# Squares and sums moved by one step, one scratch buffer shared, and the attention's Exp in two halves

**Profiler page.** How to read it: one execution, slowest core, us unless ns; L and a number is a source line. 1 busy time by engine, 2 the same in 40 slices (tenths; PEclk the granted TensorE clock), 3 DMA queues, 4 the chain that set the end, 5 groups by cost and what they waited for, 6 DMA issues and landing times. The chain is left out here.

```text
span 3367.1 us, 53624 instructions
## 1 busy us (share of the span) xinstructions
PE 3142.3 (93%) x18984; PEld 1774.3 (53%) x18984; DVE 2103.0 (62%) x6476; ACT 1706.6 (51%) x3219; POOL 560.1 (17%) x696
## 2 busy tenths in 40 slices
PE   7999999999996788998998758999999999999998
PEld 3455555555554433444344435566666666666665
DVE  3233343343346567778776648777777777777783
ACT  2243343433443366656555325666666666666662
POOL 0000000000002334434442221111111111111110
PEclk9999999999998799999999889999999999999999
DMA  5110111101100200000000030000000000001000
GB/s 191 58 54 29 56 38 48 67 32 42 60 10 14 87 9 9 7 17 15 12 13 13 10 146 23 17 23 23 23 23 26 23 23 29 29 29 29 24 25 29
DMA packets 77763, 120.81 MB, mean 36 GB/s; under 512 B 10083, under 2 KB 66088, under 8 KB 72376
## 3 DMA queue, kind: packets, MB, share of 16 engines
q1 hardware_dynamic: 77496, 117.37, 10.3%
HBM read 96.33 MB, written 16.83 MB: 34 GB/s over the span
## 5 line engine op out<-in xcount | busy, mean ns | idle before, releaser
L2608 PE MATMUL wps<-w_wqkv,w_hT 128*128 128x512 f32 x768 | 375.8, 613 | 3.1 <-DMA w_wo<-in_wwo 3.1
L1244 ACT ACTIVATE bb_pr<-ps 128x2048 f32<-128x2048 f32 x128 | 240.2, 1877 | 245.3 <-PE ps L1763 244.7
L2201 POOL TENSOR_TENSOR w_rn<-w_n,w_mhalf 128x16 f32<-128x16 f32 x64 | 186.4, 2913 | 1006.5 <-DVE w_n L2395 1006.5
L1179 POOL TENSOR_TENSOR b_routs<-b_rins,b_expo 128x4 f32<-128x4 f32 x88 | 89.9, 1022 | 1387.3 <-DVE b_rins L1398 1387.3
L2646 PE MATMUL wps<-w_xnT,w_w 128*128 128x512 f32 (+1 forms) x704 | 317.3, 593 | 2.6 <-DVE w_xnT L2458 1.4
L2229 ACT ACTIVATE w_pr<-w_sm,w_nmx,w_rn 128x256 f32<-128x256 f32 (+1 forms) x512 | 286.9, 566 | 1.1 <-DVE w_nmx L2376 0.3
L635 PE MATMUL ps<-xT,b_late 128*128 128x512 f32 x512 | 247.6, 606 | 4.3 <-DMA rb<-in_eb 4.3
L651 PE MATMUL ps<-hid,b_late 128*128 128x512 f32 x512 | 240.8, 592 | 0.0
L2646 PEld LDWEIGHTS wps<-w_xnT,w_w 128*128 128x128 f32 (+1 forms) x704 | 132.2, 188 | 151.6 <-issue 146.4
L2608 PEld LDWEIGHTS wps<-w_wqkv,w_hT 128*128 128x128 f32 x768 | 132.0, 191 | 121.0 <-issue 121.0
L2238 ACT ACTIVATE w_qkr<-wps 128x512 f32<-128x512 f32 x128 | 75.5, 590 | 233.7 <-PE wps L2608 233.7
(11 more groups left out here) (330 smaller groups left out, 6430.0 us busy)
## 6 DMA issues: line engine op xcount, KB each, us to landing
b_late<-in_ew SPq DMA_DIRECT2D x32, 1024.0 KB, 6.8
w_xa<-xs SPq DMA_DIRECT2D x16, 512.0 KB, 3.9
w_xin<-xs SPq DMA_DIRECT2D x64, 128.0 KB, 4.2
xT<-in_xT SPq DMA_DIRECT2D x8, 512.0 KB, 3.8
xres<-in_x SPq DMA_DIRECT2D x32, 128.0 KB, 2.2
x<-x1t SPq DMA_DIRECT2D x32, 128.0 KB, 1.7
b_mod<-ada SPq DMA_DIRECT2D x16, 256.0 KB, 3.1
xs<-bb_wb SPq DMA_DIRECT2D x8, 512.0 KB, 2.9
```

Source lines behind the costliest of these rows:

```text
L1244: a.activation(pr[:, G % 2], ps[:, SC:SC + 4], ACT.Exp, scale=DH ** -0.5).then_inc(p_ok, 1)
L2201: g.tensor_tensor(rn[:, i % 2, t], n2[:, n % 2, 1], mhalf[:], ALU.pow).then_inc(nr_ok, 1)
L2608: ins = te.matmul(to, hT[:, i % 2, k, t * P:(t + 1) * P], wqkv[:, i // B, k, s * 512:(s + 1) * 512], start=(k == 0), stop=(k == KD - 1))
```

**Timings so far.**

- median of 3 runs: 3369.25 us (3368.89 to 3370.51)
- the profiled execution: 3368.89 us, span of its records 3367.1 us
- PE busy: 3142.3 us (93%)
- DVE busy: 2103.0 us (62%)
- ACT busy: 1706.6 us (51%)
- POOL busy: 560.1 us (17%)
- first and last Exp of the ball block: at 1144.0 and 1839.7 us
- mean granted TensorE clock: 0.972

**Computes.**

```
residual = x
xn = layer_norm(logmap0(x))
xm = expmap0(xn * (1 + sc_msa) + sh_msa)
q, k, v = (_to_heads(plin(xm, w, b)) for w, b in ...)
scores = einsum('bhqd,bhkd->bhqk', logmap0(q), logmap0(k)) / sqrt(HD)
attn = softmax(scores)
out_h = expmap0(einsum('bhqk,bhkd->bhqd', attn, logmap0(v)))
attn_out = plin(_from_heads(out_h), w_o, b_o)
x = mobius_add(residual, expmap0(g_msa * logmap0(attn_out)))
residual = x
xn = layer_norm(logmap0(x))
xm = expmap0(xn * (1 + sc_mlp) + sh_mlp)
ff = plin(plin(xm, w_f1, b_f1), w_f2, b_f2)
out = mobius_add(residual, expmap0(g_mlp * logmap0(ff)))
```

**Patch.** The Exp of a step becomes two instructions of two heads' banks each; both are awaited by TensorE before it reads the result or writes the banks. The squares of the hidden layer (ScalarE) and their sums (GpSimd) move from the step after their product (G-1) to its own step (G), and on ScalarE from just behind the Exp to the end of the step. The squares of the first normalised rows move from the step after the rows to their own step, and those of the second rows from 29 and 30 to 28 and 29; the question for the first rows' root moves from -22 to -23. VectorE makes the rows of a step before it empties the hidden layer's banks, not after. TensorE's sums of the hidden norms move ahead of the step's other products. The buffer of the second rows, u2, becomes a view of the hidden squares' buffer, fsq, with a wait of the rows on the previous sequence's sums.

```diff
--- before.py
+++ after.py
@@ -973,7 +973,7 @@
         uT2 = sb("uT2", [P, KD, L])
         fT = sb("fT", [P, MF, L])
         fsq = sb("fsq", [P, 2, L])
-        u2 = sb("u2", [P, NT, D])
+        u2 = fsq[:].rearrange("p s (h d) -> p (s h) d", d=D)
         acc = sb("acc", [P, L])
 
     S = 4 * G4
@@ -1041,6 +1041,8 @@
             yield "zk", tile_due(G, 7)
         if tile_due(G, 0) is not None:
             yield "ur", tile_due(G, 0)
+        if at(G, 45) is not None:
+            yield "fn", at(G, 45)
         for p in range(2):
             if at(G, 18 + p) is not None:
                 yield f"wo{p}", at(G, 18 + p)
@@ -1052,8 +1054,6 @@
                 yield f"f{m}", among(G, F1)[0]
         if among(G, F2):
             yield f"y{among(G, F2)[1]}", among(G, F2)[0]
-        if at(G, 45) is not None:
-            yield "fn", at(G, 45)
 
     place = {}
     for G in STEPS:
@@ -1078,7 +1078,7 @@
 
     def roots_asked(G):
 
-        for kind, after in (("m1", 21), ("n1", 51), ("u2", 31), ("r1", 25), ("r2", 27), ("p1", -31), ("p2", -29), ("n2", 52), ("u", -22), ("m2", 21), ("f", 45)):
+        for kind, after in (("m1", 21), ("n1", 51), ("u2", 31), ("r1", 25), ("r2", 27), ("p1", -31), ("p2", -29), ("n2", 52), ("u", -23), ("m2", 21), ("f", 45)):
             if at(G, after) is not None:
                 yield kind, at(G, after)
 
@@ -1090,17 +1090,17 @@
 
     def squares_due(G):
 
-        if rows_due(G - 1):
-            yield ("u",) + rows_due(G - 1)
+        if rows_due(G):
+            yield ("u",) + rows_due(G)
         for p in range(2):
             if at(G, 19 + p) is not None:
                 for t in (2 * p, 2 * p + 1):
                     yield "a", at(G, 19 + p), t
                     yield "w", at(G, 19 + p), t
         for p in range(2):
-            if at(G, 29 + p) is not None:
+            if at(G, 28 + p) is not None:
                 for t in (2 * p, 2 * p + 1):
-                    yield "u2", at(G, 29 + p), t
+                    yield "u2", at(G, 28 + p), t
         if among(G, YS):
             yield ("a2",) + among(G, YS)
             yield ("w2",) + among(G, YS)
@@ -1228,9 +1228,9 @@
             if tile_due(G, 2) is not None:
                 inverse_roots(tile_due(G, 2))
             pooled[0] = ch.base + ch.n
-            if among(G - 1, F1):
-                for m in among(G - 1, F1)[1]:
-                    squares_summed(among(G - 1, F1)[0], m)
+            if among(G, F1):
+                for m in among(G, F1)[1]:
+                    squares_summed(among(G, F1)[0], m)
 
         return step
 
@@ -1241,7 +1241,8 @@
             act.wait_ge(s_mm, G + 1)
             if G >= 2:
                 act.wait_ge(pv_mm, G - 1)
-            a.activation(pr[:, G % 2], ps[:, SC:SC + 4], ACT.Exp, scale=DH ** -0.5).then_inc(p_ok, 1)
+            a.activation(pr[:, G % 2, 0:2], ps[:, SC:SC + 2], ACT.Exp, scale=DH ** -0.5).then_inc(p_ok, 1)
+            a.activation(pr[:, G % 2, 2:4], ps[:, SC + 2:SC + 4], ACT.Exp, scale=DH ** -0.5).then_inc(p_ok, 1)
 
         def row_squares(f, t):
             act.wait_ge(u_ok, f * NT + t + 1)
@@ -1349,9 +1350,6 @@
         def step(G):
             if attends(G + 1):
                 probabilities(G + 1)
-            if among(G - 1, F1):
-                for m in among(G - 1, F1)[1]:
-                    hidden_squares(among(G - 1, F1)[0], m)
             if tile_due(G, 0) is not None:
                 turned_rows(tile_due(G, 0))
             if at(G, 24) is not None:
@@ -1366,16 +1364,16 @@
                 queries(tile_due(G, 7))
             if at(G, 33) is not None:
                 turned_rows2(at(G, 33))
-            if rows_due(G - 1):
-                row_squares(*rows_due(G - 1))
+            if rows_due(G):
+                row_squares(*rows_due(G))
             for p in range(2):
                 if at(G, 19 + p) is not None:
                     update_squares(at(G, 19 + p), 2 * p)
                     update_squares(at(G, 19 + p), 2 * p + 1)
             for p in range(2):
-                if at(G, 29 + p) is not None:
-                    row_squares2(at(G, 29 + p), 2 * p)
-                    row_squares2(at(G, 29 + p), 2 * p + 1)
+                if at(G, 28 + p) is not None:
+                    row_squares2(at(G, 28 + p), 2 * p)
+                    row_squares2(at(G, 28 + p), 2 * p + 1)
             if among(G, YS):
                 output_squares(*among(G, YS))
             if at(G, 22) is not None:
@@ -1386,6 +1384,9 @@
                 logarithm("r", at(G, 26))
             if at(G, 53) is not None:
                 hyperbolic(at(G, 53), th2_ask, th2_ok)
+            if among(G, F1):
+                for m in among(G, F1)[1]:
+                    hidden_squares(among(G, F1)[0], m)
 
         return step
 
@@ -1593,7 +1594,7 @@
                 dve.wait_ge(ld_m2, b * 16 + 16)
                 s.ts(mod[:, 1, 1], mod[:, 1, 1], 1.0, None, ALU.add)
                 if b:
-                    filled(dve, "fu1", b - 1)
+                    dve.wait_ge(acc_ok, b * MF)
             ch.link(v.scalar_tensor_tensor(out=u2[:, t], in0=X(c), scalar=mv[:, c, 0:1], in1=mod[:, 1, 1],
                                            op0=ALU.subtract, op1=ALU.mult))
             v.scalar_tensor_tensor(out=u2[:, t], in0=u2[:, t], scalar=SCALE1[:, c:c + 1], in1=mod[:, 1, 0],
@@ -1712,19 +1713,19 @@
                 step_factors(at(G, 54), th2_ok, fac2_ok)
             if at(G, 56) is not None:
                 result(at(G, 56))
-            if at(G, -22) is not None:
-                ask_rows(at(G, -22))
+            if at(G, -23) is not None:
+                ask_rows(at(G, -23))
             if at(G, -21) is not None:
                 limit_rows(at(G, -21))
             if tile_due(G, 7) is not None:
                 keys(tile_due(G, 7))
-            if among(G, F1):
-                for m in among(G, F1)[1]:
-                    hidden(among(G, F1)[0], m)
             if rows_due(G):
                 rows(*rows_due(G))
             if at(G, 33) is not None:
                 turned_rows2(at(G, 33))
+            if among(G, F1):
+                for m in among(G, F1)[1]:
+                    hidden(among(G, F1)[0], m)
             if tile_due(G, 1) is not None:
                 projected(tile_due(G, 1))
             if at(G, 21) is not None:
@@ -1758,7 +1759,7 @@
                 emptied(pe, "zq", b * NT + NT - 1)
                 emptied(pe, "zk", b * NT + NT - 1)
             if G:
-                pe.wait_ge(p_ok, G)
+                pe.wait_ge(p_ok, 2 * G)
             for r in range(4):
                 ins = te.matmul(ps[:, SC + r], kTs[b % 2][W * r:W * r + W, g, k * P:(k + 1) * P], qTs[b % 2][W * r:W * r + W, g],
                                 start=True, stop=True)
@@ -1771,7 +1772,7 @@
                 pe.wait_ge(z_ok, 2 * (b * NT + NT))
             if k == 0 and G:
                 pe.wait_ge(raw_ok, G // 4)
-            pe.wait_ge(p_ok, G + 1)
+            pe.wait_ge(p_ok, 2 * G + 2)
             for r in range(4):
                 ins = te.matmul(ps[W * r:W * r + W, PV], vals[b % 2][:, k, 4 * g + r], pr[:, G % 2, r],
                                 start=(k == 0), stop=(k == NT - 1))
@@ -1858,6 +1859,8 @@
                 turn_heads(tile_due(G, 7))
             if tile_due(G, 0) is not None:
                 turn_rows(tile_due(G, 0))
+            if at(G, 45) is not None:
+                hidden_norms(at(G, 45))
             for p in range(2):
                 if at(G, 18 + p) is not None:
                     project(at(G, 18 + p), p)
@@ -1868,8 +1871,6 @@
                     hidden(among(G, F1)[0], m)
             if among(G, F2):
                 second(*among(G, F2))
-            if at(G, 45) is not None:
-                hidden_norms(at(G, 45))
             if attends(G):
                 values(G)
```

**Estimate beforehand.** The prediction took TensorE, busy 638 of 710 us in the block's stage, to bound the kernel. Its terms, 4 + 8 + 8 + 2 - 9 - 4, summed to 9 us slower: 3378 us, between 3354 and 3400 us.

**Outcome.** New time over old: 1.0083, so slower.

The changed kernel takes 3396.64 us (median of 4 runs, 3395.10 to 3400.56) against 3369.22 us of the kernel before (now 4 runs): a ratio of 1.0083, 95% interval 1.0065 to 1.0100, so it is slower by 27.4 us. The profiled execution has a span of 3394.3 us, 27.2 us more than before.

The account below looks back on a forecast made before the run.

Parts of the forecast that it names:

- the squares: ScalarE's squares in their own step, before the next Exp, wait for late VectorE: 8 us lost for hidden, 8 us for second rows.
- the norms' term: TensorE's sums of the hidden norms ahead of the second product, in the drained tail: 2 us lost.
- the copies behind the Exp: On ScalarE, copies behind the Exp no longer wait for squares: a gain of 4 us.
- the step that the prediction read: Step whose Exp began at 1440.39; delayed by squares it would end near 1446.1, next scores began at 1445.35: about 1 us lost.
- The split Exp: ScalarE's second Exp instruction costs about 0.16 us a step, felt in roughly 40 to 60 steps: 4 us lost.
- VectorE's order: Rows moved ahead fill VectorE's idle time before the first hidden rows, about 1.2 us a sequence: a gain of some 9 us.

**Why the direction was right and the size three times too small.**

The prediction was 3378 us, 9 us more than before, with a range up to 3400; the kernel took 3396.64 us, 27.4 us more. The direction was right, and so was one of the two causes, the squares; the other was put at almost nothing, and the sum was too small.

**The main cause of the loss is that two kinds of work were put ahead of what others wait for.** One is TensorE's sums of the hidden norms, now ahead of the second feed-forward product. Put back alone, they bring the changed kernel from 3396.64 to 3378.33 us; moved ahead alone in the kernel before, they cost 14.5 us (ratio 1.0045, 1.0029 to 1.0062). The other is the squares on ScalarE, now ahead of the next Exp. Put back alone, they bring the changed kernel to 3379.66 us; with the norms in their old place, the squares in the new one make the difference between 3369.30 us (ratio to before 0.9991) and 3378.33 us (1.0027), 9 us by the medians and 12 by the ratios. With both put back, nothing measurable of the loss is left. In the times the two are of nearly the same size; in the profiles, from the block's first Exp to its last result, the norms are the larger (16.8 us against 10.4 us where the other is in place, 12.9 us against 6.5 us where it is not). Together they cost 5 to 8 us more than their single costs added up, which a sum of separate terms could not give.

**The step that failed: the norms' term.** The prediction gave the sums of the norms ahead of the second product 2 us, in the drained tail alone. It measured 14.5 us alone and 18.3 us with the rest of the change. Without this term the sum gave 7 us, and the changed kernel with only the norms put back lost 9 us.

- In the tail, the 2 us had no working beside them; they are about what the eight small matmuls last (0.95 us), for two sequences. What counts is what they wait for: squares on ScalarE, then sums on GpSimd, one after the other, so that they began 4.2 us after the start of the last hidden rows. The second product was ready the whole time, and before it filled exactly this gap. It started 0.9 us after the start of the last hidden rows in the old order and 5.9 us after it in the new. This happens for the two last sequences, and the tail grew from 128.1 to 140.1 us; with the norms put back it was 128.1 us again. Part of the 12 us is TensorE's clock: the tail's matmuls were busy 94.7 us at a mean granted clock of 0.82, and 90.9 us at 0.87 with the norms put back.
- In the stage before, the term was left out. There the norms cost 4.8 us in the changed kernel, 3.3 us without the squares' move and 9.9 us alone in the kernel before, each from one profiled execution: TensorE waits for GpSimd, then for a ring bank that the norms' place in the ring has shifted (1.42 us in the step shown), and part of its work falls to the lower clock. In one such step the product of 16 matmuls took 6.39 us at a granted clock of 0.50, against 3.72 us.

**The squares: the mechanism was right, the size only in the sum.** Forecast were 8 + 8 us lost and 4 us won by the copies behind the Exp, 12 us net; 9 to 17 us were measured, as told above. The mechanism was that ScalarE, which had waited for the scores (244.7 us in all, ahead of the Exp), would wait for VectorE instead, and start the Exp late. The profile shows it: the idle time ahead of the Exp that the scores end fell to 144.0 us, the squares' wait for VectorE rose from 27.3 to 75.0 us for the hidden layer and from 4.1 to 29.5 us for the second rows, and TensorE's for the Exp from 54.0 to 91.3 us; with the squares put back it was 52.3 us. In the step that the prediction read, the next scores waited 1.50 us for the Exp, where about 0.75 us (1445.35 to 1446.1) was reckoned. ScalarE's loads of activation tables are no rival: between 1130 and 2010 us there are 28 of 1.28 us in both kernels.

How the loss comes about is not what was reckoned, about 1 us in each sequence for each of the two kinds of squares, all of it kept. Counted from the start of its own first Exp, in each of the four middle sequences the tenth Exp came 4.5 to 5.5 us later than before, and the next sequence's first Exp at most 1.1 us later, so most is given back. Other waits of TensorE became shorter meanwhile: that for VectorE's transpose of the attention's output fell from 23.9 to 13.2 us at the weight loads. The last two sequences kept 3.9 and 3.6 us. Not all of this is the squares': with the norms put back the two kept 0.4 and 4.8 us, and with both put back nothing and 1.9 us. That the sum came near the measured size is in part luck. The 4 us for the copies were not measured by themselves.

**The split Exp: too dear on ScalarE, and unclear in the time.** The prediction gave it 0.16 us a step, in 40 to 60 steps that wait for the Exp (the profile before has 36 such waits, the one after 53), and 4 us in the end. Two halves overlap and take 1.93 us where the whole took 1.88, so 0.05 us a step. With the Exp whole again, the changed kernel took 3389.67 us, 7 us less by the medians, and none of its runs was as slow as the fastest with the split; but its stage was only 1.3 us shorter in the profile. Together with VectorE's order the split made no difference (0.9991, 0.9982 to 1.0001). Where the 7 us come from stays open.

**VectorE's order: a gain in the profile, not in the times.** Forecast was a gain of 9 us. With the order put back the stage took 716.5 us in place of 707.5, but the kernel 3399.84 us in place of 3396.64, with overlapping intervals. That its gain balances the split Exp fits the sign of all these differences, and is not shown.

Not tried was the shared buffer on its own. VectorE's rows waited 14.6 us for GpSimd's sums through it, and they wait as long in the kernel with only the norms put back (14.6 us), which loses 9 us; so what is told of the squares is that of the squares and this wait together.

**What to carry to other kernels.**

Before work is moved up in an engine's program, ask not how long it takes but what it waits for, and what ready work will then stand behind it: a few small matmuls that need a result from two other engines cost 14.5 us here because a ready product had covered their wait. Price a reordering separately for the steady state and for the drained tail, since here the middle sequences gave most of a delay back and the tail kept its 12 us. And when an engine looks idle ahead of its critical instruction, work placed in that gap is free only if its own inputs come before that instruction's.

**What the runs showed of the hardware.**

Waiting came with a second price through TensorE's clock: in the kernel with only the norms' sums moved, the busy time for the same matmuls between the first and the last Exp rose from 627.7 to 638.4 us, with the mean granted clock at 0.94 in place of 0.96. In one place TensorE had been busy for 1.71 us of 4 before the granted clock stood at 0.50, and a product of 16 matmuls took 6.39 us in place of 3.72 us. With the norms in their old place the busy time is 628.6 us even where the squares cost time, so not every wait brings the clock down; what decides it was not tried.

Two Exps of 128x1024 elements in a row take 1.93 us from start to end, 0.05 us more than one of 128x2048, although each is recorded with 1.02 us.
